# Causal attention over all tokens: query chunks taken from the last to the first

### What is the reference?

```python
def _L1_attn_a_ref(x, WQ, WK, WV, WO):
    h, S, dk = 16, x.shape[-2], 8
    Q, K, V = (_split_heads(x @ W.T, h) for W in (WQ, WK, WV))
    scores = jnp.einsum('bhqd,bhkd->bhqk', Q, K) / jnp.sqrt(jnp.float32(dk))
    causal = jnp.tril(jnp.ones((S, S), dtype=bool))
    scores = jnp.where(causal, scores, NEG)
    m = jnp.max(scores, axis=-1, keepdims=True)
    e = jnp.exp(scores - m)
    attn = e / jnp.sum(e, axis=-1, keepdims=True)
    out = jnp.swapaxes(jnp.einsum('bhqk,bhkd->bhqd', attn, V), -3, -2).reshape(*x.shape[:-1], -1)
    return out @ WO.T
```

### Which lines change?

The order of the chunks is reversed where the attention is causal: 3, 2, 1, 0. `cq` stays the position in that order, and `base(cq)` is the first query of the chunk at that position. The numbers of steps are now 32, 24, 16 and 8, and the numbers of max jobs 64, 64, 32 and 32. The rules for placing the jobs, the buffers and the latent attention's order stay as they were.

```diff
+        order = list(range(CHUNKS))[::-1] if causal else list(range(CHUNKS))
+
+        def base(cq):
+            return FT * order[cq]
+
         def last_tile(cq):
-            return (cq + 1) * FT // P if causal else KT
+            return (base(cq) + FT) // P if causal else KT
...
         def first_col(cq, kt):
-            return max(0, P * kt - FT * cq) if causal else 0
+            return max(0, P * kt - base(cq)) if causal else 0
...
         def key_pieces(cq):
-            return 2 if not causal or (cq + 1) * FT > CH else 1
+            return 2 if not causal or base(cq) + FT > CH else 1
...
-                    diag = causal and P * kt >= FT * cq
+                    diag = causal and P * kt >= base(cq)
...
-                                                    QS[:, hp, a, FT * cq + c0:FT * cq + FT], start=True,
+                                                    QS[:, hp, a, base(cq) + c0:base(cq) + FT], start=True,
...
-                        q0 = FT * cq + P * qt
+                        q0 = base(cq) + P * qt
```

More of the change, by code:

```diff
@@ L1342, in _ @@
                         cq, qt, k, hp, a = args
-                        w = min(CH, (FT * cq + P * qt + P if causal else T) - CH * k)
+                        w = min(CH, (base(cq) + P * qt + P if causal else T) - CH * k)
                         h = HP * a + hp
@@ L1367, in _ @@
                     else:
-                        xs = X[:, FT * cq:FT * cq + FT]
+                        xs = X[:, base(cq):base(cq) + FT]
                         nc.vector.scalar_tensor_tensor(out=xs, in0=ps[:, 0:FT], scalar=COLS[:, 7:8], in1=xs,
@@ L1380, in _ @@
                             row = 64 * a + ROWS + part
-                            sp.dma_start(QS[row:row + 1, :, a, FT * cq:FT * cq + FT],
+                            sp.dma_start(QS[row:row + 1, :, a, base(cq):base(cq) + FT],
                                          NP[HP * a:HP * a + HP, cq % 2, part, :]).then_inc(S["rows_in"], 16)
```

### Where does the old version spend its time?

One profiled execution on the slowest core, in us unless ns is written; L12 is line 12 of the kernel. 1 busy time (PEld: TensorE's weight loads), 2 busy tenths in 40 slices (PEclk: granted clock), 3 DMA queues, 4 the chain that ended last, 5 costly groups with the idle time before them and its releaser, 6 DMA issues. The chain is left out here.

```text
span 3300.0 us, 75955 instructions; the slowest of 8 cores (3278.3 to 3300.0 us)
## 1 busy us (share of the span) xinstructions
PE 3004.2 (91%) x28080; PEld 2065.6 (63%) x28080; DVE 2529.7 (77%) x5339; ACT 1928.7 (58%) x3829; POOL 1333.2 (40%) x1340
## 2 busy tenths in 40 slices
PE   6987999999999996999789999999999779858985
PEld 2444777777777773243367777777777534435763
DVE  6736999999999982877199999999999577254535
ACT  3355777777777772255567777777777533412221
POOL 1004766666665551000076656566656210022310
PEclk8898999999999996699899999999999889977876
DMA  1003122222222111000131213121211020010000
GB/s 49 2 1 99 47 64 60 59 55 59 58 65 55 47 30 44 1 1 1 48 78 43 70 46 77 46 67 49 64 46 51 11 79 2 1 66 7 2 2 7
DMA packets 47188, 136.91 MB, mean 41 GB/s; under 512 B 10340, under 2 KB 13103, under 8 KB 45416
## 3 DMA queue, kind: packets, MB, share of 16 engines
q1 hardware_dynamic: 46824, 132.06, 15.1%
HBM read 55.71 MB, written 0.52 MB: 17 GB/s over the span
## 5 line engine op out<-in xcount | busy, mean ns | idle before, releaser
L695 POOL TENSOR_TENSOR f_t<-f_t 128x512 f32<-128x512 f32 x384 | 489.9, 1276 | 399.0 <-DVE f_t L538 397.6
L1328 ACT ACTIVATE h_e<-banks 128x1024 f32<-128x1024 f32 (+1 forms) x288 | 281.2, 977 | 322.9 <-PE banks L1230 235.2
L687 POOL TENSOR_TENSOR f_pn<-f_pr,f_ri 128x384 f32<-128x384 f32 x384 | 324.6, 845 | 229.9 <-DVE f_ri L590 226.0
L1345 DVE TENSOR_REDUCE h_nm<-banks 128x1 f32<-128x512 f32 (+3 forms) x640 | 358.9, 603 | 67.7 <-PE banks L1268 40.6
L295 PE MATMUL banks<-f_k,f_q 64*64 64x96 f32 x6144 | 337.0, 249 | 0.0
L411 ACT ACTIVATE f_pr<-f_sb 128x384 f32<-128x384 f32 x384 | 201.1, 524 | 182.9 <-DVE f_sb L578 182.0
L295 PEld LDWEIGHTS banks<-f_k,f_q 64*64 64x64 f32 x6144 | 264.5, 132 | 69.2 <-issue 69.2
L1268 PE MATMUL banks<-h_ks,h_qs 128*128 128x512 bf16 (+3 forms) x640 | 244.2, 401 | 28.8 <-DVE h_nm L1345 15.0
L535 DVE TENSOR_TENSOR f_t<-banks,f_lt 128x512 f32<-128x512 f32 x384 | 258.5, 673 | 14.5 <-ACT f_sq L417 10.4
L318 PE MATMUL banks<-f_pt,f_v 96*64 96x64 f32 x6144 | 263.2, 228 | 0.1
L275 PE MATMUL banks<-c_ident,f_qn 128*128 128x128 f32 x1536 | 253.6, 288 | 7.8 <-DVE f_qn L561 3.5
(11 more groups left out here) (257 smaller groups left out, 6768.4 us busy)
## 6 DMA issues: line engine op xcount, KB each, us to landing
f_v<-f_vt SPq DMA_DIRECT2D x96, 384.0 KB, 4.5
f_v<-f_vt SPq DMA_DIRECT2D x96, 256.0 KB, 3.8
f_wraw<-in_f_wa SPq DMA_DIRECT2D x60, 256.0 KB, 3.4
f_v<-f_vt SPq DMA_DIRECT2D x96, 128.0 KB, 2.3
f_w<-in_f_w SPq DMA_DIRECT2D x12, 533.0 KB, 4.0
f_wo<-in_f_wo SPq DMA_DIRECT2D x12, 512.0 KB, 4.8
h_stack<-in_h_stack SPq DMA_DIRECT2D x3, 1536.0 KB, 10.3
f_k<-in_f_wa SPq DMA_DIRECT2D x2, 1536.0 KB, 8.4
```

The source lines that it names most:

```text
L687: nc.gpsimd.tensor_tensor(PN[:, a % 2, :, :], PR[:, a % 2, :, :], RI[:, a % 2, :].rearrange("p (j o) -> p j o", o=1).broadcast_to([P, 4, NK]),
L695: nc.gpsimd.tensor_tensor(T3[:, n % 3, :], T1[:, n % 2, :], T2[:, n % 2, :], ALU.add).then_inc(S["t3_done"], 1)
L1328: nc.scalar.activation(E[:, n % EBUF, :, :, c0:FT], ps[:, :, :, c0:FT], ACT.Exp, scale=scale).then_inc(S["exp_done"], 1)
L1345: nc.vector.tensor_reduce(out=NM[:, cq % 2, k, qt, h:h + 1], in_=ps[:, 0:w], axis=AX, op=ALU.max, negate=True).then_inc(S["job_done"], 1)
```

### How fast was the old version?

| | |
|---|---|
| time, median of 3 runs | 3302.15 us (3300.97 to 3302.6) |
| the profiled execution's own time | 3301.84 us |
| its span, slowest core | 3300.0 us |
| spans of the eight cores | 3278.3 to 3300.0 us |
| PE (TensorE) busy | 3004.2 us (91%) |
| DVE (VectorE) busy | 2529.7 us (77%) |
| ACT (ScalarE) busy | 1928.7 us (58%) |
| POOL (GpSimd) busy | 1333.2 us (40%) |

### What was predicted before the run?

VectorE was taken to bound the first chunk's maxima and TensorE the steps. Each of two attention stages loses 29 us and wins about 15, so 14 us, twice, 28 us: 3330 us, range 3312 to 3350.

### Did it help?

The kernel now needs 1.1% more time.

| | before | after |
|---|---|---|
| time, median of 6 executions | 3302.38 us (3300.97 to 3305.16, and one of 3449.93 that the ratio leaves out) | 3339.68 us (3335.26 to 3343.31) |
| ratio, 95% interval | | 1.0113 (1.0099 to 1.0127) |
| span of the slowest core, profiled execution | 3300.0 us (core 7) | 3337.9 us (core 1) |
| span of core 7 | 3300.0 us | 3322.9 us |
| mean of the eight spans | 3291.3 us | 3323.7 us |

The change makes the kernel 1.1% slower, 37 us. The forecast was 3330 us in a range of 3312 to 3350, 28 us more than before.

What follows compares the result with a forecast made beforehand.

Steps and rivals of the forecast that it cites:

- 29 us more per attention: First chunk's maxima ahead of all steps: 12 us before, 41 us on VectorE after, adding 29 us to each attention.
- 41 us for the 64 reductions: Longest chunk's maxima, now first: 48 reductions of 682 ns and 16 of 544 ns on VectorE, 41 us.
- The term of the narrow ones: Shortest chunk's 32 small maxima, first before the change: 12 us, from 66 to 78, with VectorE full.
- about 16 us per attention: Steps and waits behind the first maxima: 158 us after, against 174 from 78 to 252 before.
- Most of the 16 us is the first chunk, whose 8 steps VectorE's reductions paced: Old first chunk: its 8 steps took 23 us because of VectorE's reductions; most of the 16 us gain lies there.
- 8 bare steps (without maxima) at 1.375 us and a wait of 6.5 us: New last chunk: 8 steps without maxima take 11 us, plus one of four waits of 6.5 us.
- 32 steps with 50 mixed maxima and a wait: New first chunk: 32 steps with 50 mixed maxima take 56 us, plus one wait of 6.5 us.
- The two in between: Middle chunks after: 24 steps with 18 wide maxima 39 us, 16 steps with 18 small ones 26, each plus a wait.
- The rate of 1.375 us: Price of one step without maxima, from the old last chunk's 32 steps in 44 us.
- The price of a maximum among steps: Added to steps with TensorE full: 0.35 us for each wide maximum, 0.22 us for each mixed one.
- The tail: Work behind the last exponential; the forecast's sums, 174 us from 78 to 252 against 158, give it no change.
- The strongest way to the other side: Longest chunk's 32 steps take maxima in free: 12 to 15 us more back per stage, 3302 us or a little below.

### Why was the prediction right, and where it was not?

**The main cause.** The kernel is slower because the maxima of the chunk that comes first stand ahead of all steps, where only VectorE's reductions set the pace, and the reversed order puts 64 wide ones there (reductions over 384 or 512 keys) instead of 32 narrow ones (128 or 256 keys). From the first reduction to the turn of the first chunk, when its maxima are complete and go out as rows, it was 11.3 us before and 38.6 after on core 7 in the first attention, and the same within 0.1 us in the second: 27 us each, 55 together. With the narrow maxima put there instead, the wide ones left out, and the order still reversed, the kernel took 0.9917 of the time before, which is 27 us less than before.

**The price ahead of the steps.** The prediction said 29 us more per attention, from 41 us for the 64 reductions. Direction and mechanism were right; the 64 reductions took 36.2 us. It multiplied the mean duration of a wide reduction, 682 ns, by their number, but their records overlap: 51 of them (mean 678 ns) filled 30.7 us, one every 602 ns. The Trainium skill, "VectorE: DVE Perf Modes", section "The DRAIN you can't avoid", says that the pipe is flushed after every operation before the next one starts, and that a next operation that is not held starts earlier. The trace agrees with the latter in that 602 ns lies below 678. The term of the narrow ones needed no such care, since a stretch of the trace gave it directly.

**The total given back.** The prediction said about 16 us per attention, 174 us down to 158 from the first turn to the last exponential. From first turn to last addition core 7 went from 188.3 to 172.2 us, 16 us. That the total was right on this core was luck, since its parts were not:

- "Most of the 16 us is the first chunk, whose 8 steps VectorE's reductions paced" was wrong. It read the 23 us from 84 to 107 us as 8 steps. They hold the steps, which ended by the turn at 99.67 us and took 16.3 us, and then the wait for the next chunk's rows, until 106.81. With that wait, chunk 0 took 22.9 us from turn to turn before, and 22.3 us as the last chunk, without a single maximum among its steps. The gain is in chunk 1 (44.9 to 34.7 us) and chunk 2 (55.0 to 46.6), which got fewer or narrower maxima.
- 8 bare steps (without maxima) at 1.375 us and a wait of 6.5 us, 17.5 us, were 22.3 us. And 32 steps with 50 mixed maxima and a wait, 62.5 us, were 53.1. The two in between, 45.5 and 32.5 us, were 46.6 and 34.7. The rate of 1.375 us came from 32 steps of which the first 8 took 15 us and the other 24 took 30: it mixed steps that share TensorE with the previous chunk's normalization, at a clock of 0.92, and steps that do not. The errors nearly cancel.
- The price of a maximum among steps was too high. With 64 wide ones added to the last chunk's steps of the kernel before, that chunk and its tail took 13 us more, 0.20 us each, and not 0.35. In part the waits were split wrongly: 6 us were taken off 107 to 148 us, which holds 3.5 us of a wait, and none off 148 to 201, which holds 5.6. Put right, the prediction's own sums give about 0.27 us for a mixed maximum and 0.25 for a wide one, in place of 0.22 and 0.35.
- The tail was taken as unchanged and grew from 13.0 to 15.5 us. The chunk before the last now has only 8 steps behind which its own normalization can run, and its final addition fell into the tail.

**The strongest way to the other side** was that 32 bare steps take their maxima in for nothing. With the 64 extra maxima among them the kernel took 1.0079 of the time before, 26 us more, so they do not.

**What the sum left out.** On core 7 the two attentions cost 27.3 - 16.1, twice, 22 us, and its span grew by 22.9 us; the forecast was 28 and the measured time grew by 37. Two things lie between. Core 7 had the longest stretch behind the first turn before, so it gained most: over the eight cores the mean gain was 13 us in one attention and 11 in the other, and the mean span grew by 32.4 us. And the metric is the slowest core, which in the profiled execution was one whose last chunk and tail took 45.1 us instead of 37.8, in both attentions. Its 196 matmuls kept TensorE busy for 34.05 us at a mean granted clock of 0.64, against 26.75 us for the same 196 at 0.82 on core 7. That is the step from core 7's 3323 to 3338 us. On another chip no core had such an end in the one execution that was profiled, and the reversed order took 3332 and 3333 us, so some 7 us of the measured 3339.68 may not come each time; three further executions there had single cores of 3337 to 3341 us at a mean clock of 0.915 to 0.917, like the slow core's 0.917. The Trainium skill, "TensorE: Matmul & The Clock Gate", Part 1, says that the clock has two states, 1.2 and 2.4 GHz, chosen by how busy TensorE has been of late. The trace fits this: the slow core's clock stood at 0.50, the lower of the two, for 17 us amid its last steps and normalization, where core 7's stood at 1.00. Filling the idle wait in front of the last chunk with matmuls kept the clock up in the wait but ends of 40 us remained on two cores, so what makes the clock fall the second time is open.

### What carries over to other kernels?

When work of one stage is hidden behind the steps of the stage in front, the first stage pays for it in full: here a wide maximum cost 0.56 us ahead of the steps and 0.20 us among them. So in such a kernel begin with the chunk whose run-ahead work is smallest, and judge an order by its first chunk's work before counting what its last chunk saves. An order that begins with the short chunk and ends with another one than the longest was not run. Take the price of a step from a stretch in which nothing else runs, and the pace of back-to-back instructions from the stretch they fill, not from their mean duration.

### What did the hardware show that was not expected?

Back-to-back VectorE reductions of 512 columns are recorded with 678 ns each but start every 602 ns. And the same 196 matmuls at the end of an attention ran at a mean granted clock of 0.64 on some cores and of 0.82 on others in the same execution, 45.1 us against 37.8 with all that depends on them, because on the former the clock fell a second time, 6.8 us after it had come back from the wait in front of them.
